# Where the padding rows of the second pass are written: among the sweep's loads, or at the head of the first pass

### What does this kernel compute?

```python
x = x + attn(layernorm(x), ctx, mask)          # 64 x 128 x 512
h = layernorm(x)
value, indices = top_k(softmax(h @ G), 2)      # 8 experts, 2 for each token
gated = silu(h @ gate_w[e]) * (h @ up_w[e])
x = x + sum over the two e of w_e * (gated @ down_w[e] + (h @ lora_A[e]) @ lora_B[e])
```

### What was edited?

Each of the eight writes is issued in an iteration `n` of the sweep's load loop, one in each iteration of `PADDED_AT`; the loop at block `RO` is gone. The bytes, the source, the targets and the semaphore are the same, as is the wait ahead of pass 2.

```diff
+PADDED_AT = [10, 12, 14, 16, 28, 40, 58, 61]
+assert len(PADDED_AT) == E
...
                     sp.dma_start(x1_rows[at:at + P, :], pad[:, D:ZW]).then_inc(padded[0], 16)
+                if n in PADDED_AT:
+                    at = (PADS + [NOWHERE])[PADDED_AT.index(n)]
+                    sp.dma_start(z_rows[at:at + P, :], pad[:]).then_inc(padded[1], 16)
                 if n + 6 in SUMS_AT:
...
             for q in range(2 * NQ):
                 if q == RO:
-                    for row in PADS + [NOWHERE]:
-                        sp.dma_start(z_rows[row:row + P, :], pad[:]).then_inc(padded[1], 16)
                     sp.wait_ge(x1_ready, B)
                     sp.wait_ge(dn_ready, 2 * E)
```

### What did one profiled run look like?

How to read it: one execution, slowest core, us unless ns; L and a number is a source line. 1 busy time by engine, 2 the same in 40 slices (tenths; PEclk the granted TensorE clock), 3 DMA queues, 4 the chain that set the end, 5 groups by cost and what they waited for, 6 DMA issues and landing times.

```text
span 532.0 us, 16151 instructions
## 1 busy us (share of the span) xinstructions
PE 499.3 (94%) x4040; PEld 437.6 (82%) x4040; DVE 470.6 (88%) x1883; ACT 343.5 (65%) x927; POOL 281.2 (53%) x381
## 2 busy tenths in 40 slices
PE   7999999999999997788899999999999999999894
PEld 7887888888887875677788798988999999989882
DVE  5899999999999996468898899988999999999785
ACT  4787888778887886466677777777444544444341
POOL 4236776677776676545444444444444544445434
PEclk9999999999999999799999999999999999999987
DMA  8999999999999989999997999958999999999822
GB/s 321 394 325 332 405 403 400 400 403 399 390 396 405 390 282 363 363 336 340 367 340 271 370 391 364 335 220 285 418 414 417 416 416 416 415 415 416 327 82 80
DMA packets 65607, 189.10 MB, mean 355 GB/s; under 512 B 9582, under 2 KB 9710, under 8 KB 65520
## 3 DMA queue, kind: packets, MB, share of 16 engines
q1 hardware_dynamic: 44352, 120.20, 60.8%
q0 software_dynamic: 20800, 67.65, 32.3%
q10 hardware_dynamic: 368, 0.22, 0.1%
HBM read 114.04 MB, written 78.73 MB: 362 GB/s over the span
## 4 chain that ended last, share of the span: by engine, by line
PE 77%; DVE 6%; issue 4%; ACT 2%; another core or an unknown queue 1%; POOL 0%; POOLq 0%; DVEq 0%; ACTq 0%
PE bank L519 12%; PE rd L519 12%; PE bank L497 11%; PE bank L370 7%; PE rd L535 7%; PE rd L536 6%; PE rd L383 4%; PE rd L410 4%; PE bank L349 4%; PE rd L411 4%; PE rd L526 3%; PE rd L390 1%; PE bank L403 1%; DVE xe L797 1%
## 5 line engine op out<-in xcount | busy, mean ns | idle before, releaser
L674 ACT COPY hT<-bank 128x512 f32<-128x512 f32 x140 | 81.9, 585 | 57.8 <-PE bank L497 51.5
L1271 POOL DMA_INDIRECT x_rows<-xe x64 | 64.5, 1008 | 44.6 <-DVE xe L797 26.9
L519 PE MATMUL bank<-wg_sb,hT 128*128 x560 | 81.5, 289 | 1.1 <-ACT hT L674 1.0
L519 PE MATMUL rd<-wg_sb,hT 128*128 x560 | 80.8, 287 | 0.0
L370 PE MATMUL bank<-cc_sb,xnT 128*128 128x136 f32 x512 | 80.1, 286 | 0.0
L519 PEld LDWEIGHTS bank<-wg_sb,hT 128*128 128x128 f32 x560 | 73.5, 192 | 1.8 <-issue 1.8
L519 PEld LDWEIGHTS rd<-wg_sb,hT 128*128 128x128 f32 x560 | 73.4, 192 | 0.1
L535 PE MATMUL rd<-dn_a,ggT_a 128*128 x140 | 67.6, 483 | 5.0 <-issue 2.4
L370 PEld LDWEIGHTS bank<-cc_sb,xnT 128*128 128x128 f32 x512 | 68.4, 191 | 0.3
L1286 POOL DMA_INDIRECT out_x<-z_shared x41 | 39.9, 973 | 42.9 <-issue 35.1
L1163 DVE SCALAR_TENSOR_TENSOR z_shared<-rd,z_shared 128x512 f32<-128x512 f32 x77 | 57.7, 749 | 1.9 <-PE rd L536 0.2
(11 more groups left out here) (171 smaller groups left out, 1187.9 us busy)
## 6 DMA issues: line engine op xcount, KB each, us to landing
cc_sb<-in_cc SPq DMA_DIRECT2D x64, 532.0 KB
z_shared<-z_rows SPq DMA_DIRECT2D x41, 516.0 KB
x_sb<-in_x SPq DMA_DIRECT2D x64, 256.0 KB
z_own<-z_rows SPq DMA_DIRECT2D x29, 516.0 KB
z_shared<-x_rows SPq DMA_DIRECT2D x36, 260.0 KB
z_own<-x_rows SPq DMA_DIRECT2D x34, 260.0 KB
z_rows<-pad SPq DMA_DIRECT2D x8, 516.0 KB
wg_sb<-in_wg SPq DMA_DIRECT2D x8, 288.0 KB
```

What stands on the lines that cost most here:

```text
L519: mm = pe.matmul(gu_ps[q % 2][:, 0:GU], hT[:, q % 2, k, :], wg_flat[:, bass.ds(at + k * GU, GU)], start=(k == 0), stop=(k == KD - 1))
L674: act.copy(hT[:, q % 2, :, :], hT_ps[q % 2][:].rearrange("p (k s) -> p k s", k=KD)).then_inc(hT_ready, 1)
L1271: pool.indirect_dma_start(out=x1_rows[:, :], out_offset=rows_at(row, ROW1), in_=row, in_offset=None, bounds_check=ROWS - 1, oob_is_err=Fal ...
```

### How long did it take before?

| what | before |
|---|---|
| median of three runs | 532.46 us |
| profiled execution: its time, its span | 533.77 us, 532.0 us |
| TensorE busy (matmul) | 499.3 us, 94% |
| VectorE busy | 470.6 us, 88% |
| ScalarE busy | 343.5 us, 65% |
| GpSimd busy | 281.2 us, 53% |
| moved by DMA | 189.10 MB, mean 355 GB/s |
| paddings of `z_rows` | 8 issues of 516.0 KB |
| paddings of `x1_rows` | 8 issues of 260.0 KB, from 32.6 to 161.9 us |
| chain that ended last | PE 77%, DVE 6%, issue 4% |

### What was expected?

The prediction took TensorE to set the pace in the sweep and the paddings to fill the DMA queues at the hand-over until about 216 us. Its sum was 532.5 - 4.3 + 0.7 = 528.9 us, between 525.5 and 533.0.

### What happened to the run time?

Run time went up by 1.1%.

The changed kernel took 537.32 us (median of 10 runs, 536.29 to 542.61), the kernel before beside it 531.82 us (10 runs). The ratio is 1.0112 with a 95% interval of 1.0074 to 1.0149, so the change costs 5.5 us by the medians, 3.9 to 7.9 by the interval.

The account below looks back on a forecast made before the run.

Parts of the forecast that it names:

- The rival that it named: Sweep: half of the 10.6 us becomes waits for context tiles, tanh still waits 4.5 us: 537 us; slower by over 0.5%: 0.11.
- the price in the sweep: Sweep: four early paddings fit under 400 GB/s, last two follow x loads, two in mid-sweep meet full queues: 0.7 us in all.
- SyncE's waits for buffers: First 130 us of the sweep: waits of 44.1 and 25.0 us, taken to mean loads go out as early as buffers allow.
- The first term of the gain: Hand-over, ScalarE's first tanh: half of its 4.5 us wait, laid to full queues, comes back, about 2.3 us.
- The second term of the gain: Hand-over, after 222 us: about 2 us come back of the four microseconds that TensorE ran at a clock of 0.50.

### Why was the prediction wrong?

The forecast was 528.9 us, 3.6 us shorter than the 532.5 us that it started from, with a sweep that pays 0.7 us and a hand-over to pass 1 that gives back 4.3 us. Measured were 537.3 us against 531.8 us. The rival that it named has half of the paddings' 10.6 us of DMA turn into waits for context tiles in the sweep, while a wait of ScalarE ahead of the first tanh stays: 537 us. It came near: the sweep lost 5.45 us and the tanh wait stayed. But what was waited for were tiles of x and not of the context, and the closeness of its total is partly chance, as the hand-over gave back 1.3 us that it does not have, and 5.3 us on top of 532.5 would have made 537.8.

**The main cause.** The sweep (some 215 us of attention and router) has next to no DMA capacity to spare, and a padding that is issued in it makes VectorE wait for tiles of x. In two traces of the changed kernel VectorE waited 5.4 and 6.6 us ahead of the statistics of these tiles, against 0.4 us before, and the stretch from tile 10 to tile 59 was longer by 5.45 and 6.30 us. It goes with the paddings that fall in it: 3.37 us with the four early ones alone, 2.17 us with the two in the middle alone, 0.04 us with the last two alone, together 5.6 us. Cut into eight pieces, the two in the middle still cost 1.76 us, so it is the bytes more than the burst. With the ring of x tiles one longer and the loads one iteration earlier, the loss fell only to 3.66 us, and TensorE waited 2.3 us for context tiles. In the time of the whole kernel the four early ones alone cost 3.0 us (interval 1.8 to 4.7).

**The step that failed: the price in the sweep, 0.7 us.** The prediction put the four early paddings at nothing, as they fall where 328 GB/s leaves room under 400, and charged 0.7 us for the two in the middle. They cost the sweep 3.37 and 2.17 us alone. Some room was there. From 40 to 53 us DMA rose from 330 to 394 GB/s, which is 64 GB/s for 13 us, 0.83 MB. (Three other traces without paddings this early have 331 to 353 GB/s there, so the figure is rough.) But the four are 2.1 MB. The remaining 1.28 MB take 3.1 us at the 408 GB/s that DMA reached from 53 us on, an estimate near the 3.37 us that they cost alone. That stretch stood at 406 GB/s before, so it could take next to nothing over. The prediction compared the first window with 400 and did not go on to ask how much the next ones could take.

How far the ceiling lies above the sweep can be read from pass 2 of the changed kernel, where DMA moves 415 GB/s for 60 us (window; busy us and instructions of TensorE, its weight loads, VectorE, ScalarE, GpSimd; granted clock; DMA share; GB/s):

```profile
420.00:480.00 60.00, 59.75 (x449) 55.48 (x448) 55.94 (x188) 28.66 (x90) 29.23 (x30) 1.00 1.03 415
```

The Trainium skill, "DMA: Bandwidth & Descriptors", section "Bandwidth", gives 435 GB/s as the ceiling of the paths into SBUF and 425 as measured with one large transfer. This case agrees in that 418 GB/s was the most in any slice of 13 us, although slices of 0.85 us go up to 437. The same section says that with both cores of an HBM domain streaming each gets about 358 GB/s. Here one core ran, and 415 was held over 60 us in block loads and scatters between HBM and SBUF; no run here shows two.

**A sign that was misread: SyncE's waits for buffers.** The prediction took the 44.1 and 25.0 us of the first 130 us, in which SyncE waited for buffers of x and of the context, as proof that loads go out early enough. They show only that every buffer was taken, by a tile in use or by a load under way. With 11 x tiles a load goes out some 8 us before the statistics need it (8.0 us for tile 20 in the kernel before). In the changed kernel the loads of tiles 20 to 25 took 7.5 us to their last packet (5.3 us before), and one released VectorE 9.87 us after its issue. The time from issue to use and the time to land had to be compared. The Trainium skill says in the same page, section "Queues, rings and completion order", that on each DMA engine "descriptors are consumed in ring order". This fits what is seen here: the padding issued at 44.75 us was moved from 48.8 to 53.3 us, and the load of x issued behind it at 47.27 us from 51.4 to 55.1 us.

**The first term of the gain, 2.3 us from the tanh wait.** The first tanh of pass 1 waits 4.5 us on a release that no engine of the profile gives, and the prediction took half of that as the work of the full queues. With all eight paddings gone from this stretch, the wait in the changed kernel is the same (total, times, longest in us):

```profile
ACT th L684 <- remote: 4.5, 1, 4.5
```

Over the whole of the wait DMA moved 362 GB/s in the kernel before and 214 GB/s in the changed one (first line before, second changed, columns as above):

```profile
215.28:219.82 4.54, 1.93 (x23) 1.69 (x21) 0.39 (x3) 0.00 (x0) 3.91 (x5) 0.94 1.03 362
219.85:224.31 4.46, 2.11 (x23) 1.68 (x21) 1.00 (x10) 0.00 (x0) 3.52 (x6) 1.00 0.84 214
```

So full queues don't make it. What does is left open. It is no table load of ScalarE, as the trace has only one, at 2.4 us, and no packet of the queues that the profile marks "instruction" falls into the wait in either of these traces, so the prediction's guess, code or a table that comes by DMA, is not borne out by them. In four of the five traces where the wait stands on the line ahead of the tanh, such a packet does end within 0.5 us of its end. In the other traces the wait was 2.9 to 4.7 us.

**The second term of the gain, about 2 us from the clock.** The prediction expected back half of four microseconds at a granted clock of 0.50. The changed kernel still has such stretches, at other times. In its first trace the clock is low once, 0.57 from 226 to 230 us; in its second it is low twice (columns as above):

```profile
209.00:213.00 4.00, 4.00 (x18) 3.43 (x19) 2.75 (x19) 2.62 (x7) 2.01 (x4) 0.57 0.97 322
230.00:234.00 4.00, 4.00 (x19) 3.64 (x19) 1.94 (x7) 1.85 (x5) 1.06 (x1) 0.60 0.86 259
```

The stretch from VectorE's sum of tile 59 to its sum of block 5, which holds the hand-over, is 1.29 and 1.48 us shorter in the two traces of the changed kernel, of the 4.3 us forecast. It is 1.86 us shorter with only the two middle paddings gone from the head of pass 1, 1.45 us with only the last two gone, and 0.40 us with the four early ones gone. So the gain does not grow with the bytes that are taken away, and as there is one trace of the kernel before, part of it can be that trace's own.

**What stays open.** The parts do not add up in time: the four early paddings, the two in the middle and the last two measure +3.0, -0.6 and -1.9 us alone by their medians, together 0.5, and the whole 5.5. The sweep does add up. So the waits for x are shown as the cause of the sweep's loss, and only for about half of the 5.5 us is it shown in time how they come through to the end. Each part has by itself the 0.4 to 1.9 us that come back at the hand-over, and the whole has them once, which makes about 2.4 of the 5.0 us. The rest is of the size of the intervals, about 2 us on each side of a ratio, and was not resolved. Nor was it tried to issue the paddings from another engine's queue, where they would not stand ahead of the loads.

### What carries over to other kernels?

A stretch with DMA below its peak is free room only up to the bytes that fit before the next full stretch: work out the bytes, not the rate, and look at the windows that follow. A sequencer that waits for buffers does not say that its loads are early; compare the time from a load's issue to its use with the time that it takes to land, and count what is put in front of it. Where a kernel is full on DMA and compute alike, filler transfers cost least behind the last load that anybody waits for: two of these paddings there cost the stretch up to tile 59 0.04 us.

### What did the runs show of the hardware?

The DMA share of the profile was of no help in finding room. It stood at 0.98 with 330 GB/s in the kernel before and at 1.03 with 394 in the changed one, both from 40 to 53 us, so a share near one still let 64 GB/s more through.

A loss of one load goes over to the whole core and stays. Tile 13 of the changed kernel was late by 1.9 us at once and never caught up with before, since TensorE and VectorE have no time to spare in the sweep: from 93 to 106 us they were busy 12.90 and 12.58 of 13.00 us in the kernel before.

The clock's low stretches differ from trace to trace, also between two of the same kernel, and go with losses of their own: tiles 60 to 63 took 1.0 to 1.6 us more than before in the five traces with a low clock at 203 to 213 us, and within 0.3 us of it in the other two. Granted clock 0.50 (1.2 GHz of 2.4) stood for the whole window from 222 to 226 us in the kernel before. In the changed kernel it was 0.57 in a window four microseconds later, after TensorE had worked 1.08 of 4 us:

```profile
222.00:226.00 4.00, 1.08 (x8) 0.57 (x6) 0.48 (x3) 1.68 (x6) 3.44 (x7) 1.00 0.97 334
226.00:230.00 4.00, 3.92 (x17) 3.59 (x18) 3.26 (x13) 2.63 (x7) 0.42 (x3) 0.57 0.79 205
```

Whether one more such stretch falls near the end, as in the trace of the kernel before at 505 us, goes with 1.3 to 2.7 us in the last stretch. That is enough to hide up to half of this change in a single pair of profiles.
